# A two-layer graph network: loads issued ahead, a product moved ahead, and a subtraction moved from VectorE to ScalarE

### What does this kernel compute?

```python
h = jnp.maximum(_layernorm(x), 0.0)
x = x + L0(h, node_vec1, edge_attr_4, edge_attr_8, weights, src, dst)
#   L0 = cos(angle) * scfeat + sin(angle) * conv
#   conv and angle come from segment_sum(messages, dst)
h = jnp.maximum(_layernorm(x), 0.0)
x = x + relu(linear(segment_sum(L1_messages(h[src], edge_attr_4), dst)))
#   L1_messages: products of the source's vectors with e0, e1: dot, cross, scaled
```

### Which lines change?

In the second pass the subtraction of the mean from the 128 main columns of each tile moves from VectorE (one operation for four tiles) to ScalarE (four Identity operations that give mean minus x, with the sign turned back at the ReLU copy). SyncE's steps are reordered: loads first, then the store of `x1` of block v-4, then the store of `h1` of block v-6; the first two blocks are loaded before the last dense steps. In the third pass VectorE forms the dot and cross products of tile n before the message of tile n-2, and the gather waits for the transposes instead of the features. In the prologue the three table transfers are issued earlier, and the column of last targets comes from the host in the same array as the rows.

```diff
         @block.sync
             sp.dma_start(t_dst[:, :], dst).then_inc(s_tab_in, 16)
+            sp.dma_start(scalars_t..., scalars_t_in...).then_inc(s_rows, 16)
             sp.wait_ge(s_fill, 1)
...
+            sp.dma_start(wp[:, :], wpack).then_inc(s_w, 16)
+            sp.dma_start(row_tab, dst_rows[:, 0:P]).then_inc(s_rows, 16)
+            sp.dma_start(edges..., edges_in...).then_inc(s_rows, 16)
             sp.dma_start(t_src[:, 0:T], src).then_inc(s_src_in, 16)
-            sp.dma_start(wp[:, :], wpack).then_inc(s_w, 16)
-            sp.wait_ge(s_fill, 2)
-            load_rows(dst_rows, s_row_in)     # with two narrow loads of t_last
+            sp.dma_start(t_row[0][0:TA, :], dst_rows[0:TA, :]).then_inc(s_row_in, 16)
+            if T > P:
+                sp.dma_start(t_row[1][0:T - P, :], dst_rows[P:T, :]).then_inc(s_row_in, 16)
             for u in range(2):
                 sp.dma_start(x_in[u], x_u[u]).then_inc(d_in[u], 16)
-            sp.dma_start(edges..., edges_in...).then_inc(s_rows, 16)
-            sp.dma_start(scalars_t..., scalars_t_in...).then_inc(s_rows, 16)
-            sp.dma_start(row_tab, dst_rows).then_inc(s_rows, 16)
...
-            for v in range(U - 2, U + 3):
+            for v in range(U - 2, U + 2):
                 step(At(0, v), last=v == U - 1)
+            sp.wait_ge(d_x1, 4 * (U - 1))
+            for j in range(2):
+                sp.wait_ge(o_st[j], 16)
+                sp.wait_ge(e_st[j], 16)
+            p2_own(At(0, 0))
+            p2_sums(At(0, 0))
+            p2_own(At(0, 1))
+            p2_sums(At(0, 1))
+            step(At(0, U + 2))
             step(At(0, U + 3), laststore=True)
...
             def p2_step(v):
-                if (v - 5).within(Q):
-                    p2_store(v - 5)           # x1, then h1
-                if v.within(Q):
-                    p2_own(v)
                 if (v - 1).within(Q):
                     p2_sums(v - 1)
+                if v.within(Q):
+                    p2_own(v)
+                if (v - 4).within(Q):
+                    p2_store_x1(v - 4)
+                if (v - 6).within(Q):
+                    p2_store_h1(v - 6)
...
         @block.gpsimd, p3_gather
-                wait(pool, m_ft, n.times(1, -7))
-                wait(pool, m_ss, n.times(1, -7))
+                wait(pool, m_ftr, n.times(1, -7))
...
         @block.scalar
+            def p2_centre(q):
+                act.wait_ge(r_ln1, q.times(1, 1))
+                wait(act, r_tr, q.times(1))
+                for t in range(GQ):
+                    ins = nc.scalar.activation(h_e[:, t * P:(t + 1) * P], x_q[q.mod(4)][:, t * XW + 32:t * XW + D],
+                                               ACT.Identity, bias=st_e[q.mod(2)][:, t, 1:2], scale=-1.0)
+                ins.then_inc(r_cen, 1)
...
-                nc.scalar.activation(eT[0][:, :], bank[0][:, :], ACT.Relu)
+                nc.scalar.activation(eT[0][:, :], bank[0][:, :], ACT.Relu, scale=-1.0)
...
                 if q.within(Q):
                     p2_root1(q)
+                    p2_centre(q)
                     p2_copy(q)
...
         @block.tensor, p2_step
-                pe.wait_ge(r_cen, q.times(1, 1))
+                pe.wait_ge(r_cen, q.times(2, 2))
...
         @block.vector, p2_centre
-                V.tensor_tensor(x3(h_e, P, GQ), x[:, :, 32:D], bc_last(stat(st_e[j], GQ, 1), P), ALU.subtract)
...
-            v.wait_ge(d_y, 2 * U)
             for q in range(8):
+                if q == 1:
+                    v.wait_ge(d_y, 2 * U)
...
             def p3_slot(n):
                 if n.within(T):
                     p3_features(n)
+                    p3_dot_cross(n)
                 if (n - 2).within(T):
                     p3_message(n - 2)
-                if n.within(T):
-                    p3_dot_cross(n)
```

More of the change, by code:

```diff
@@ L146, in gnn_kernel @@
         t_next = sb("t_next", [P, T], i32)
-        t_last = two("t_last", [P, 1], i32)
-        t_row = two("t_row", [P, P], i32)
+        t_row = two("t_row", [P, P + 1], i32)
         c_row = two("c_row", [P, P])
@@ L321, in gnn_kernel @@
         r_ang = sem("p2_angle_steps")
-        r_cen = sem("p2_centred")
+        r_cen = sem("p2_rows_and_rest_centred")
         r_sin = sem("p2_sines_ready")
@@ L380, in _ @@
             sp.dma_start(t_dst[:, :], dst).then_inc(s_tab_in, 16)
+            sp.dma_start(scalars_t.rearrange("q f p -> (q f) p"), scalars_t_in.rearrange("q f p -> (q f) p")).then_inc(s_rows, 16)
             sp.wait_ge(s_fill, 1)
@@ L383, in _, with load_rows @@
             sp.dma_start(t_next[P - 1:P, 0:T - 1], dst[0:1, 1:T]).then_inc(s_tab_in, 16)
+            sp.dma_start(wp[:, :], wpack).then_inc(s_w, 16)
+            sp.dma_start(row_tab, dst_rows[:, 0:P]).then_inc(s_rows, 16)
+            sp.dma_start(edges.rearrange("p t f -> p (t f)"), edges_in.rearrange("p t f -> p (t f)")).then_inc(s_rows, 16)
             sp.dma_start(t_src[:, 0:T], src).then_inc(s_src_in, 16)
-            sp.dma_start(wp[:, :], wpack).then_inc(s_w, 16)
-            sp.wait_ge(s_fill, 2)
[L389 to L395, removed]
-            load_rows(dst_rows, s_row_in)
+            sp.dma_start(t_row[0][0:TA, :], dst_rows[0:TA, :]).then_inc(s_row_in, 16)
+            if T > P:
+                sp.dma_start(t_row[1][0:T - P, :], dst_rows[P:T, :]).then_inc(s_row_in, 16)
             for u in range(2):
                 sp.dma_start(x_in[u], x_u[u]).then_inc(d_in[u], 16)
-            sp.dma_start(edges.rearrange("p t f -> p (t f)"), edges_in.rearrange("p t f -> p (t f)")).then_inc(s_rows, 16)
-            sp.dma_start(scalars_t.rearrange("q f p -> (q f) p"), scalars_t_in.rearrange("q f p -> (q f) p")).then_inc(s_rows, 16)
-            sp.dma_start(row_tab, dst_rows).then_inc(s_rows, 16)
+            def load_rows(rows, signal):
+                sp.dma_start(t_row[0][0:TA, 0:P], rows[0:TA, :]).then_inc(signal, 16)
+                sp.dma_start(t_row[0][1:TA, P:P + 1], rows[0:TA - 1, P - 1:P], allow_slow_non_contiguous=True).then_inc(signal, 16)
+                if T > P:
+                    sp.dma_start(t_row[1][0:T - P, 0:P], rows[P:T, :]).then_inc(signal, 16)
+                    sp.dma_start(t_row[1][0:T - P, P:P + 1], rows[P - 1:T - 1, P - 1:P], allow_slow_non_contiguous=True).then_inc(signal, 16)
             sp.wait_ge(s_flag, 1)
@@ L407, in _ @@
                 sp.wait_ge(s_src_in, 16)
-                sp.wait_ge(s_row_in, n_row)
+                sp.wait_ge(s_row_in, n_row // 2)
                 with sp.Fori(0, Q) as a:
@@ L541, in p2_sums, with p2_store_x1 @@
                 sp.dma_start(cv[q.mod(4)], sum_tab[q.times(1)]).then_inc(r_cv[q.mod(4)], 16)
-            def p2_store(q):
+            def p2_store_x1(q):
                 j = q.mod(2)
@@ L546, in p2_store, with p2_store_h1 @@
                 sp.dma_start(x1_tab[q.times(1)], x1[j][:, 0:GQ * D]).then_inc(r_stx[j], 16)
+            def p2_store_h1(q):
+                j = q.mod(2)
                 sp.wait_ge(r_h1, q.times(1, 1))
@@ L551, in p2_step @@
             def p2_step(v):
-                if (v - 5).within(Q):
-                    p2_store(v - 5)
+                if (v - 1).within(Q):
+                    p2_sums(v - 1)
                 if v.within(Q):
                     p2_own(v)
-                if (v - 1).within(Q):
-                    p2_sums(v - 1)
-            for v in range(8):
+                if (v - 4).within(Q):
[3 more added lines that the diff above has]
+            for v in range(U - 2, U + 2):
+                step(At(0, v), last=v == U - 1)
+            sp.wait_ge(d_x1, 4 * (U - 1))
[7 more added lines that the diff above has]
+            step(At(0, U + 2))
+            step(At(0, U + 3), laststore=True)
+            for j in range(2):
+                sp.wait_ge(e_st[j], 16 * ((Q + 1 - j) // 2))
+                sp.wait_ge(o_st[j], 16 * ((Q + 1 - j) // 2))
+            sp.wait_ge(d_x1, 4 * U)
+            p2_own(At(0, 2))
+            p2_sums(At(0, 2))
+            p2_own(At(0, 3))
+            for v in range(4, 8):
                 p2_step(At(0, v))
@@ L563, in _ @@
                     p2_step(At(i, c))
-            for v in range(Q - 1, Q + 5):
+            for v in range(Q - 1, Q + 6):
                 p2_step(At(0, v))
@@ L615, in _ @@
             nc.gpsimd.memset(t_next[:, :], N + 5).then_inc(s_fill, 1)
-            nc.gpsimd.memset(t_last[0][:, :], -1)
-            nc.gpsimd.memset(t_last[1][:, :], -1).then_inc(s_fill, 1)
             nc.gpsimd.memset(eps[:, :], EPS)
@@ L1288, in _ @@
                 v.wait_ge(k_tab, 64 + n_row)
-            v.wait_ge(s_row_in, n_row)
+            v.wait_ge(s_row_in, n_row // 2)
             for h in range(2 if T > P else 1):
                 r = min(T - h * P, P)
-                ins = V.tensor_tensor(c_row[h][0:r, :], t_row[h][0:r, :], t_last[h][0:r, :].to_broadcast([r, P]), ALU.is_equal)
```

(5 more changed lines are left out.)

### What does the profiler show before the change?

How to read it: one execution, slowest core, us unless ns; L and a number is a source line. 1 busy time by engine, 2 the same in 40 slices (tenths; PEclk the granted TensorE clock), 3 DMA queues, 4 the chain that set the end, 5 groups by cost and what they waited for, 6 DMA issues and landing times.

```text
span 2203.9 us, 52353 instructions
## 1 busy us (share of the span) xinstructions
PE 1692.9 (77%) x12130; PEld 1589.0 (72%) x12130; DVE 1717.1 (78%) x6498; ACT 1374.2 (62%) x4121; POOL 1511.6 (69%) x1636
## 2 busy tenths in 40 slices
PE   6898898988989889898896655555547777777775
PEld 2698898988989888888886555455536666666665
DVE  2689999999998989989896777777746666666665
ACT  2588788877878778787786555545534444444443
POOL 3388878888888888877885354554557777777775
PEclk9999999999999999999998666665669999999999
DMA  5467777767776777767776555665644444444442
GB/s 190 134 245 244 250 256 244 243 243 248 256 248 242 239 250 258 249 238 242 247 253 235 164 193 191 202 203 190 200 131 118 124 134 140 137 128 134 139 141 82
DMA packets 191073, 441.04 MB, mean 200 GB/s; under 512 B 45342, under 2 KB 75356, under 8 KB 190878
## 3 DMA queue, kind: packets, MB, share of 16 engines
q1 hardware_dynamic: 143806, 366.02, 47.9%
q0 software_dynamic: 47232, 74.64, 12.6%
HBM read 215.26 MB, written 233.02 MB: 203 GB/s over the span
## 4 chain that ended last, share of the span: by engine, by line
PE 44%; DVE 24%; issue 11%; ACT 9%; DMA 6%; SPq 2%; POOL 2%; DVEq 1%; ACTq 0%; POOLq 0%
DVE st L1239 6%; PE bank L1015 5%; PE bank L1010 4%; PE bank L1191 4%; PE bank L1199 3%; ACT h L794 3%; PE bank L1016 3%; PE bank L1119 3%; PE bank L1212 3%; DVE st_e L1239 3%; PE bank L1200 2%; PE bank L1213 2%; DMA cv<-sum_tab 2%; DMA hb<-sum_tab 2%; PE bank L1093 2%
## 5 line engine op out<-in xcount | busy, mean ns | idle before, releaser
L686 POOL TENSOR_TENSOR yo<-x,h 128x320 f32<-128x320 f32 x392 | 363.2, 946 | 123.4 <-ACT h L794 116.0
L1015 PE MATMUL bank<-wp,hT 128*128 128x160 f32 x1568 | 374.2, 320 | 0.0
L637 POOL DMA_INDIRECT h_all<-h,i_put x196 | 197.6, 1008 | 216.2 <-issue 187.0
L794 ACT ACTIVATE h<-x,nmr,inv 128x160 f32<-128x160 f32 x784 | 342.2, 515 | 0.6 <-DVE nmr L1243 0.6
L637 POOL DMA_INDIRECT out<-yo,i_put x196 | 205.3, 1048 | 109.2 <-issue 88.3
L1015 PE MATMUL bank<-wp,eT 128*128 128x160 f32 x784 | 241.3, 397 | 49.4 <-ACT eR L927 43.7
L979 ACT ACTIVATE tot<-bank 128x160 f32<-128x160 f32 x196 | 59.7, 304 | 327.5 <-PE bank L1213 325.9
L1016 PE MATMUL bank<-wp,hR 128*128 128x64 f32 x1568 | 259.4, 247 | 0.0
L1016 PEld LDWEIGHTS bank<-wp,hR 128*128 128x128 f32 x1568 | 255.5, 190 | 0.0
L1387 DVE SCALAR_TENSOR_TENSOR x<-bank,scl,x_all 128x160 f32<-128x160 f32 x784 | 253.7, 365 | 1.0 <-PE bank L1016 0.6
L630 POOL DMA_INDIRECT h<-h_all,i_src x196 | 195.8, 999 | 68.4 <-issue 60.4
(11 more groups left out here) (164 smaller groups left out, 5385.8 us busy)
## 6 DMA issues: line engine op xcount, KB each, us to landing
x_all<-in_xa SPq DMA_DIRECT2D x98, 644.0 KB, 5.7
h_all<-h SPq DMA_DIRECT2D x98, 640.0 KB, 3.8
out<-yo SPq DMA_DIRECT2D x98, 640.0 KB, 4.1
q_row<-row_tab SPq DMA_DIRECT2D x98, 256.0 KB, 4.1
sum_tab<-tot SPq DMA_DIRECT2D x49, 322.0 KB, 3.7
own_tab<-x_d SPq DMA_DIRECT2D x49, 322.0 KB
x_all<-own_tab SPq DMA_DIRECT2D x49, 322.0 KB, 3.1
x_tab<-x SPq DMA_DIRECT2D x49, 320.0 KB
```

The lines of the kernel that those rows point to most:

```text
L637: nc.gpsimd.indirect_dma_start(rows, bass.IndirectOffsetOnAxis(ap=index[:, t:t + 1], axis=0), tiles_of[:, t * D:(t + 1) * D], None, bounds ...
L686: ins = nc.gpsimd.tensor_tensor(yo[j][:, a:b], x1[j][:, a:b], h1[j][:, a:b], ALU.add)
L794: ins = nc.scalar.activation(h1[j][:, k * D:(k + 1) * D], x1[j][:, k * D:(k + 1) * D], ACT.Relu, bias=nmr2[j][:, k:k + 1], scale=inv2[j][: ...
L1015: nc.tensor.matmul(dst_ps, main[:, t * P:(t + 1) * P], wp[:, w:w + D], start=True, stop=False)
```

### How long did it take before?

| what | value |
|---|---|
| time, median of 3 runs | 2208.88 us (2205.89 to 2211.06) |
| the profiled execution: its own time, its span | 2205.67 us, 2203.9 us |
| busy over the span | DVE 78%, PE 77%, POOL 69%, ACT 62% |
| 0 to 55 us: PE, DVE, ACT, POOL busy | 33.12, 11.66, 11.43, 17.49 us |
| 1300 to 1500 us (second pass): the same | 114.08, 155.18, 108.37, 101.87 us; PEclk 0.66 |
| 1700 to 2100 us (third pass): the same | 289.33, 264.92, 168.24, 286.03 us; PEclk 1.00 |
| prologue, chain that ended last | SyncE issue of line 394: 6.84 us; transfer into `row_tab`: 8.13 us, ends at 22.32 us |
| from first to second pass, chain | store `own_tab` 4.58 us, load `cv` 5.77 us, lands at 1216.27 us |
| second pass, one block: VectorE's main centring (line 1561) | 683 ns |
| second pass, one block: transposes on TensorE (lines 1010, 1011) | 1.12 and 0.23 us |
| third pass, TensorE line 1191 waits for VectorE line 1742 | 110.7 us in 139 waits |
| third pass, VectorE line 1749 waits for TensorE line 1201 | 133.4 us in 139 waits |
| third pass, GpSimd: mean of a scatter, of a gather | 1053 ns, 997 ns |

### Faster or slower?

The edit saved 4.0% of the run time.

The changed kernel takes 2120.28 us (median of 4 runs, 2119.37 to 2121.12) against 2207.39 us for the kernel before, measured with it: a ratio of 0.9604, 95% interval 0.9588 to 0.9621, 87 us less.

| stretch | before, us | after, us | difference |
|---|---|---|---|
| start to the first product of the hidden net | 24.4 | 21.0 | -3.4 |
| from there to the first `h1` of the second pass | 1205.0 | 1200.1 | -4.9 |
| second pass, first to last `h1` operation | 379.5 | 342.3 | -37.2 |
| last `h1` operation to the first gather of the third pass | 10.2 | 8.9 | -1.3 |
| first gather to last scatter of the third pass | 575.6 | 536.1 | -39.5 |

The account below looks back on a forecast made before the run. It took ScalarE's loop to bound the second pass and GpSimd's requests the third; savings of 25 + 39 + 8 + 8 = 80 us off 2209 gave 2129 us, 8 in 10 between 2090 and 2168.

Parts of the forecast that it names:

- the two small terms: Prologue, and the passage between the first two passes: 8 us saved in each.
- Second pass, forecast 25 us: Second pass: loading ahead and moved centring cut a block from 7.9 to 7.35 us, 0.5 us on 49 blocks.
- a loop through ScalarE: Second pass: ScalarE's old work, four Identity operations and its wait for transposes bound a block at 7.2 to 7.5 us.
- The centring as a relief: Second pass: main centring moved off VectorE frees 0.68 us; with loading ahead, about 6 us a block but for ScalarE.
- Third pass, forecast 39 us: Third pass: dot and cross before the message, GpSimd then bounds a tile at 2.65 us, 0.2 us saved on 196 tiles.
- Prologue, forecast 8 us: Prologue: three table transfers leave before the slow issue of 6.84 us, so the hidden net starts 8 us earlier.
- First to second pass, forecast 8 us: Between the first two passes: early loads of two blocks take store, load and landing partly off the chain, 8 us.
- The way to a slower end: Second pass ScalarE loop 9 us a block through later store, third pass gains only 20 us: 2227 us; slower 0.05.

### Why the prediction came close, and which of its terms missed

The forecast was 2129 us with 2090 to 2168; 2120.28 us was measured, 87 us faster where 80 had been forecast. The main cause of the outcome is two reorderings. In the second pass the loads of the sums no longer queue on SyncE behind a store that waits for the newest norm: with the stores put back ahead of the loads the kernel took 2201.85 us, 82 us more. In the third pass VectorE forms dot and cross products before it waits for TensorE's message product: with that order put back it took 2161.41 us, 41 us more. The third part of the change, the centring on ScalarE, works against the gain: with it back on VectorE, and all else kept, the kernel took 2093.16 us, 27 us less.

These three do not add up to 87 us, as the order and the centring act on each other. Within the second pass, from its first to its last `h1` operation, the loads in front save 66 us where the centring stays on VectorE (379.5 to 313.2 us), and the centring on ScalarE takes 29 of them back (342.3 us). The sum of the forecast came within 7 us because misses of both signs met in it: 12 us too little for the second pass, and 7 us too much for the two small terms.

- **Second pass, forecast 25 us, measured 37.** The waits for the sums (36.6 us in 200) vanish, and a loop through ScalarE takes over, as was forecast. The mis-sized term is the length of that loop, 7.35 us a block forecast and 7.13 measured. The forecast's own terms, 4.3 us of old work, 1.4 us for the new operations and 1.3 to 1.5 us of wait for the transposes, add up to 7.0 to 7.2 us only; measured were 4.16 (5.43 less 1.27), 1.27 and 1.59. The Trainium skill, page "ScalarE: Activation LUTs", section "What ACT_TABLE_LOAD costs", gives about 280 ns plus 0.833 ns an element for an operation with a bias pointer, and an overlap of 93 ns: an estimate of 1.27 us for four of 128 columns, and the trace agrees (389 ns for one, 1.26 to 1.27 us for four). The wait itself was not quite what the forecast had in mind: in about every second block the transposes stood behind TensorE's products of the block before (they began at 1405.75 us, the rows were centred at 1404.98), and not behind the centring.
- **The centring as a relief, 0.68 us a block off VectorE, with "about 6 us" a block if ScalarE's loop did not forbid it.** VectorE has 5.57 us of work a block of 7.13 in the changed kernel, so its busy time was no limit there. With the centring left on VectorE the block took 6.53 us, and VectorE was busy 95% of the time. The forecast saw that ScalarE's loop would bind, but not that the move then loses by itself: relieving the busiest engine of the pass before (155 of 200 us) onto ScalarE made the block 0.6 us longer.
- **Third pass, forecast 39 us, measured 39.5.** GpSimd does take over as the bound. With one output scatter in four left out the pass lost 62.8 us, 1.28 us a request, while the engine stayed busy for 233 of 300 us. The tile came to 2.70 us and not 2.65, since the gather's mean request grew from 997 to 1040 ns and the scatter's from 1053 to 1067. That the sum came out even so is partly luck, for the forecast had one tile time for all. From tile 20 to the last (by the starts of TensorE's last feature transpose, 1624.5 to 2101.2 us) a tile takes 2.72 us, where it took 2.87 (1685.0 to 2187.1 us), which gives 25 us; the other 14 us come from the first 20 tiles, 45.1 us in place of 58.8. This is read from the two traces.
- **Prologue, forecast 8 us, measured 3.4.** This step failed: that the tables leave 8 us earlier means that the hidden net starts 8 us earlier. The table `row_tab` was indeed issued at 6.33 us in place of 14.19, and the net's first loads at 15.84 in place of 22.33. But these loads took 4.8 us to land where they had taken 2.1, with the first node rows, of 9.6 us in place of 3.5, in flight beside them. So the net started at 20.98 us, not at 16.4. This is read from the two traces; no run separates it.
- **First to second pass, forecast 8 us, measured 6.** The last dense sum is 2.3 us earlier and the first `h1` of the second pass 8.3 us earlier. This, too, is read from the traces alone.
- **The way to a slower end** that was feared, 9 us a block in ScalarE's loop through the later store of `h1`, did not come: ScalarE waited for that store once in the changed kernel's second pass, 2.2 us near its end.

### What carries over to other kernels?

When a stretch waits both on a load and on a busy engine, first look at what the load itself waits for in its issuing queue: a store that waits for the newest result, placed ahead of a load, ties the load's landing into the compute ring. Work moved off the busiest engine onto one that is 54% busy can still cost time (27 us here), if it lands in that engine's chain just before a wait for its own result. Once the wait between two engines is opened, count the requests of the engine that issues the gathers and scatters: its gaps of 0.3 us don't count as busy, and yet they belong to its limit.

### What did the runs show of the hardware that was not expected?

- A switch of ScalarE's tables costs about 1.3 us here: the load of 1.28 us starts 0.02 us after `h1` ends (1393.93 us plus 1.75, then 1395.70), and the sine starts 0.02 us after the load ends (1395.70 us plus 1.28, then 1397.00). The Trainium skill, page "ScalarE: Activation LUTs", section "What ACT_TABLE_LOAD costs", puts a switch at about 2.66 us with a drain; the measurement differs and decides: two switches for two blocks cost 2.6 us, and not the 5.3 us that an estimate from that figure gives.
- An indirect request of 128 rows takes GpSimd about 1.05 us (means of 1.04 for a gather and 1.07 for a scatter in the third pass) plus 0.30 us of gap in an unbroken row, and each one left out saved 1.28 us, the gap included.
- In the third pass TensorE's granted clock fell from 1.00, the level of 2.4 GHz throughout, to a mean of 0.94, so that part of the stretch ran at 1.2 GHz, although the pass got faster. TensorE now waits irregularly, up to 2.6 us for its features where each wait had been at most 0.9. After one such wait, from 1865.42 to 1868.02 us, the granted clock was 0.65 from 1868 to 1870 us, 0.50 from there to 1872 us and 1.00 from there to 1876 us; a pair of products with 160 columns took 0.74 us at 1870.24 us and 0.43 us at 1872.94 us. With fewer scatters, and waits of at most 1.4 us, the clock was 1.00 again, with TensorE busy for 255 of 300 us. As GpSimd sets the tile, no price of it could be read.
